# A PSUM bank of its own for decay sums, key products and pair transposes in a chunked delta-rule attention kernel

**Trace summary.** The page is one execution under the profiler, slowest core; times in us unless marked ns, Lnnn a source line. Parts: engine busy times, 40 slices in busy tenths (PEclk is TensorE's granted clock), DMA queues, the critical chain, the costliest instruction groups (busy, mean ns, idle before and its releaser), DMA issues. The chain is left out here.

```text
span 1214.6 us, 29460 instructions; the slowest of 8 cores (1208.2 to 1214.6 us)
## 1 busy us (share of the span) xinstructions
PE 1103.7 (91%) x10292; PEld 956.2 (79%) x10292; DVE 917.5 (76%) x1974; ACT 880.2 (72%) x2370; POOL 675.9 (56%) x748
## 2 busy tenths in 40 slices
PE   3677799999999999999999999999999988589998
PEld 3455678888888888888888888888888876378887
DVE  3647688888888888888898988888888854243444
ACT  3367778888888888888888888888888853244441
POOL 3134446666565656666555566556666543269772
PEclk9969899999999999999999999999999988789999
DMA  3100000000000000000000000000000001024300
GB/s 68 45 9 10 10 11 15 15 23 21 17 24 19 19 19 19 19 19 19 24 23 18 20 20 19 19 19 20 19 10 11 10 19 53 17 87 156 104 1 18
DMA packets 38559, 33.06 MB, mean 27 GB/s; under 512 B 5264, under 2 KB 34192, under 8 KB 38416
## 3 DMA queue, kind: packets, MB, share of 16 engines
q1 hardware_dynamic: 37440, 31.08, 8.9%
q10 hardware_dynamic: 976, 0.10, 0.1%
HBM read 30.65 MB, written 0.52 MB: 26 GB/s over the span
## 5 line engine op out<-in xcount | busy, mean ns | idle before, releaser
L1119 DVE SCALAR_TENSOR_TENSOR at_conv<-bank,conv_w,at_conv 128x511 f32<-128x511 f32 x336 | 249.9, 744 | 27.4 <-ACT at_conv L924 17.1
L692 PE MATMUL bank<-x_s,w_s 128*128 128x512 f32 (+1 forms) x768 | 200.6, 396 | 13.3 <-DVE at_conv L1119 11.5
L692 PEld LDWEIGHTS bank<-x_s,w_s 128*128 128x128 f32 x768 | 135.5, 195 | 39.8 <-DVE at_conv L1119 9.7
L1311 POOL TENSOR_SCALAR_AFFINE_SELECT at_spread<-tab_g 128x1024 fp32r<-128x1024 f32 x64 | 76.1, 1190 | 103.2 <-PE bank L742 103.2
L1016 ACT ACTIVATE at_inv<-bank 128x512 f16<-128x512 f32 x160 | 96.3, 602 | 36.8 <-PE bank L801 34.7
L1179 DVE TENSOR_TENSOR at_x_l<-bank,level_mask 128x512 f16<-128x512 f32 x128 | 88.3, 690 | 36.5 <-PE bank L782 36.3
L823 PE MATMUL bank<-at_resid_r,at_inv_t 128*128 128x128 f32 x512 | 105.2, 292 | 4.0 <-DVE at_resid_r L1208 2.2
L1353 POOL TENSOR_TENSOR at_k_dec<-at_k_tok,at_last_decay 128x256 f32<-128x256 f32 x128 | 78.8, 620 | 43.5 <-PE bank L823 43.5
L924 ACT ACTIVATE at_conv<-bank,conv_w 128x512 f32<-128x512 f32 x112 | 76.9, 686 | 33.5 <-PE bank L692 33.0
L795 PE MATMUL bank<-at_inv_h,at_x_l 128*128 128x64 f16 x1536 | 79.8, 196 | 19.0 <-ACT at_x_l L1036 12.2
L1021 ACT ACTIVATE at_inv_h<-bank 128x512 f16<-128x512 f32 x160 | 96.4, 602 | 0.0
(11 more groups left out here) (187 smaller groups left out, 3006.5 us busy)
## 6 DMA issues: line engine op xcount, KB each, us to landing
w_raw<-in_w_proj SPq DMA_DIRECT2D x60, 128.0 KB, 2.6
moe_w_raw<-in_w SPq DMA_DIRECT2D x14, 512.0 KB, 4.7
at_w_o<-in_w_out SPq DMA_DIRECT2D x16, 256.0 KB, 2.7
w_raw<-in_w_proj SPq DMA_DIRECT2D x15, 256.0 KB, 3.1
moe_wo_raw<-in_wo SPq DMA_DIRECT2D x7, 512.0 KB, 5.7
w_raw_first<-in_w SPq DMA_DIRECT2D x2, 512.0 KB, 6.0
w_raw<-in_w_proj SPq DMA_DIRECT2D x1, 768.0 KB, 6.5
pre_x_pre<-in_x SPq DMA_DIRECT2D x1, 512.0 KB, 6.7
```

The source lines that it names most:

```text
L692: last = mm(a_bank(name, g)[:, 0:cols.stop - cols.start], w_s[:, a, kt, w_cols(j)], x_s[:, b, kt, cols], start=(n == 0), stop=(n == KT * 3 ...
L1119: tap = nc.vector.scalar_tensor_tensor(rows, ahead, weight, rows, ALU.mult, ALU.add)
```

**Starting point.**

| | before |
|---|---|
| median of 3 runs | 1217.55 us |
| profiled execution, its time | 1216.65 us |
| profiled execution, span of its slowest core | 1214.6 us |
| TensorE busy (matmul) | 1103.7 us, 91% |
| VectorE busy | 917.5 us, 76% |
| ScalarE busy | 880.2 us, 72% |
| GpSimd busy | 675.9 us, 56% |
| DMA, mean of the span | 27 GB/s |

**Computes.**

```python
# one chip, batch 4, sequence 1024, width 256; L0_attn_ref of the reference, cut
mixed = hidden_states @ W_qkv            # then a causal convolution of 4 taps and silu; split into q, k, v
z = (hidden_states @ W_z)
beta = jax.nn.sigmoid(hidden_states @ W_b)
g = -jnp.exp(A_log) * jax.nn.softplus(hidden_states @ W_a + dt_bias)
q = _l2norm(q) * DK ** (-0.5)            # 16 heads of 128, each serving two of the 32 value heads
k = _l2norm(k)
def step(S, inp):                        # scanned over the 1024 positions
    qt, kt, vt, gt, bt = inp
    S = S * jnp.exp(gt)[..., None, None]
    kv_mem = jnp.einsum('bhk,bhkv->bhv', kt, S)
    delta = (vt - kv_mem) * bt[..., None]
    S = S + kt[..., None] * delta[:, :, None, :]
    o = jnp.einsum('bhk,bhkv->bhv', qt, S)
    return (S, o)
gated = core * _silu(z)
gated = gated * jax.lax.rsqrt(jnp.mean(gated * gated, axis=-1, keepdims=True) + EPS) * norm_w
out = gated.reshape(Bb, Ll, VAL_DIM) @ W_out
# then x = layernorm(x + out), a routed mixture of 8 experts (2 of 8 per token), and a second layernorm
```

**Patch.** Decay sums, key products (kk), query products (qk) and pair transposes share one PSUM bank, which they use in turn; the inversion's levels keep three banks, and the chunk chains get two where they had three. The f16 operands of the inversion (b_h, inv, inv_h) are doubled, one copy for even groups and one for odd. The decay mask, before an affine_select on GpSimd over the exponentiated decays, becomes a product on TensorE: an identity times a constant of -30000 below the diagonal is summed ahead of the log decays, so that the exponential gives zero there. The state update after the last own chunk of each head, which nothing reads, is left out (F_sw1 and F_key1 of the half 1). All four orders are new.

```diff
@@ -73,38 +73,38 @@
...
-        B_q2/0:1 F_ks1/1:1 L_ks1/1:1 B_x2/0:1 O_qm0/1:1 B_q3/0:1 A_p2/1:1 B_x3/0:1 A_p3/1:1 B_q4/0:1 F_w01/1:1
-        L_w01/1:1 B_x4/0:1 L_bw1/1:1 F_bw1/1:1 B_q5/0:1 L_cw1/1:1 A_b0/1:1 F_cw1/1:1 D_0/1:1 B_x5/0:1 L_sw1/1:1
-        O_qm1/1:1 B_kk/1:1 L_w00/0:0 D_1/1:1 A_b1/1:1 F_ks0/0:0 L_bw0/0:0 A_p0/0:0 L_cw0/0:0 A_t2/1:1 O_out/0:1
-        L_sw0/0:0 B_qk/1:1 A_p1/0:0 L_ks1/0:0 B_t2/1:1 A_p2/0:0 B_q0/1:1 A_t0/0:0 F_w00/0:0 F_sw1/1:1 B_x0/1:1
-        F_bw0/0:0 L_w01/0:0 B_q1/1:1 A_p3/0:0 B_x1/1:1 F_cw0/0:0 L_bw1/0:0 B_q2/1:1 F_sw0/0:0 L_cw1/0:0 B_x2/1:1
-        F_ks1/0:0 O_gt/1:1 B_q3/1:1 O_qm0/0:0 B_x3/1:1 F_w01/0:0 A_b0/0:0 B_q4/1:1 L_sw1/0:0 B_x4/1:1 F_bw1/0:0
-        A_t3/1:1 B_q5/1:1 F_cw1/0:0 L_ks0/1:0 D_0/0:0 A_p0/1:0 F_sw1/0:0 B_x5/1:1 A_t2/0:0 D_1/0:0 B_kk/0:0 O_qm1/0:0
-        F_ks0/1:0 L_w00/1:0 A_z/0:0 A_p1/1:0 F_w00/1:0 L_bw0/1:0 O_out/1:1 B_t2/0:0 A_t3/0:0 L_cw0/1:0 F_bw0/1:0
-        B_q0/0:0 A_z/1:0 B_x0/0:0 F_cw0/1:0 A_t0/1:0 B_q1/0:0 L_sw0/1:0 F_sw0/1:0 B_x1/0:0 O_gt/0:0 A_t1/1:0
+        O_gt/0:1 B_x1/0:1 L_w01/1:1 A_t1/1:1 B_q2/0:1 O_qm0/1:1 F_w01/1:1 B_x2/0:1 A_p2/1:1 B_q3/0:1 L_bw1/1:1
+        F_bw1/1:1 B_x3/0:1 L_cw1/1:1 D_1/1:1 B_q4/0:1 L_sw1/1:1 F_cw1/1:1 A_p3/1:1 B_x4/0:1 A_b0/1:1 F_ks0/0:0
+        O_qm1/1:1 B_q5/0:1 B_kk/1:1 B_x5/0:1 A_p1/0:0 L_w00/0:0 A_b1/1:1 F_w00/0:0 L_bw0/0:0 A_p0/0:0 L_cw0/0:0
+        F_bw0/0:0 L_sw0/0:0 B_t2/1:1 L_ks1/0:0 O_out/0:1 B_q0/1:1 A_t2/1:1 F_cw0/0:0 B_qk/1:1 L_w01/0:0 B_x0/1:1
+        F_sw0/0:0 A_p2/0:0 B_q1/1:1 L_bw1/0:0 F_ks1/0:0 A_t0/0:0 B_x1/1:1 L_cw1/0:0 D_0/0:0 B_q2/1:1 A_p3/0:0 O_gt/1:1
+        L_sw1/0:0 B_x2/1:1 A_b0/0:0 F_w01/0:0 O_qm0/0:0 D_1/0:0 F_bw1/0:0 B_q3/1:1 L_ks0/1:0 F_cw1/0:0 A_t3/1:1
+        A_p0/1:0 F_sw1/0:0 L_w00/1:0 B_x3/1:1 A_t2/0:0 F_ks0/1:0 B_q4/1:1 L_bw0/1:0 B_kk/0:0 B_x4/1:1 A_t3/0:0
+        O_qm1/0:0 F_w00/1:0 A_z/0:0 L_cw0/1:0 B_q5/1:1 F_bw0/1:0 A_p1/1:0 F_cw0/1:0 L_sw0/1:0 B_x5/1:1 B_t2/0:0
+        O_out/1:1 B_q0/0:0 L_ks1/1:0 A_z/1:0 F_sw0/1:0 B_x0/0:0 A_t0/1:0 D_0/1:0 B_q1/0:0 F_ks1/1:0
...
@@ -124,6 +124,11 @@
...
+FRONT_BANK_USES = ["D_0", "D_1", "B_kk", "B_qk", "B_t2"]
+BANK_GROUPS = [(A_BANK_USES, 2), (FRONT_BANK_USES, 1), (C_BANK_USES, 2)]
+BEFORE_FIRST = -30000.0
...
@@ -505,10 +510,11 @@
...
-        b_h = sb("b_h", [P, UNITS, P], F16)
+        b_h = sb("b_h", [P, 2, UNITS, P], F16)
+        below = sb("below", [P, HALF, P], F16)
...
-        inv = sb("inv", [P, UNITS, P], F16)
-        inv_h = sb("inv_h", [P, UNITS, P], F16)
+        inv = sb("inv", [P, 2, UNITS, P], F16)
+        inv_h = sb("inv_h", [P, 2, UNITS, P], F16)
...
@@ -523,14 +529,15 @@
...
-        bank_a, bank_b, bank_c = psum[0:2], psum[2:5], psum[5:8]
+        bank_a, bank_b, front, bank_c = psum[0:2], psum[2:5], psum[5], psum[6:8]
...
+        front_table = bank_table(FRONT_BANK_USES, 1)
...
-        x_filled, after_rounded = sem("x_filled"), sem("after_rounded")
+        x_filled, after_rounded, below_made = sem("x_filled"), sem("after_rounded"), sem("below_made")
...
@@ -600,6 +607,10 @@
...
+        def updates(kind, chunks):
...
+            return chunks - chunks // CH if kind == OWN and chunks > 0 else chunks
...
@@ -678,6 +695,11 @@
...
+            def wait_front_bank(name, on):
+                before = front_table[use_key(name, on)][1]
+                if before:
+                    wait(pe, *front_reader(*before))
...
@@ -735,35 +757,36 @@
...
             def decay_sums(p):
...
-                    wait(pe, *((x_ready[LEVELS - 1], g), (inv_ready[LEVELS - 2], g))[p])
-                    out = bank_b[p][:].rearrange("p (u i) -> p u i", u=HALF)
+                        wait(pe, below_made, 1)
+                    wait_front_bank(f"D_{p}", g)
+                    out = front[:].rearrange("p (u i) -> p u i", u=HALF)
+                    mm(out, consts["ident_h"][:], below[:], start=True, stop=False)
                     for i in range(2):
-                        last = mm(out, after_r[:], spread[:, i], start=(i == 0), stop=(i == 1))
+                        last = mm(out, after_r[:], spread[:, i], start=False, stop=(i == 1))
...
             def key_products(g):
...
-                wait(pe, inv_t_ready[LEVELS - 1], g)
+                wait_front_bank("B_kk", g)
...
-                    last = mm(bank_b[2][:, b * P:(b + 1) * P], keys, keys, start=True, stop=True)
+                    last = mm(front[:, b * P:(b + 1) * P], keys, keys, start=True, stop=True)
...
             def query_products(g):
...
-                wait(pe, decay_ready[0], g + 1)
+                wait_front_bank("B_qk", g)
...
-                    last = mm(bank_b[0][:, b * P:(b + 1) * P], kT[:, g % SLOTS, b, :], qT[:, g // KINDS % 2, b, :],
+                    last = mm(front[:, b * P:(b + 1) * P], kT[:, g % SLOTS, b, :], qT[:, g // KINDS % 2, b, :],
...
             def transpose_pairs(g):
...
-                wait(pe, decay_ready[1], g + 1)
+                wait_front_bank("B_t2", g)
...
-                    last = nc.tensor.transpose(bank_b[1][:].bitcast(F16)[:, u * P:(u + 1) * P], inv_h[:, u, :],
+                    last = nc.tensor.transpose(front[:].bitcast(F16)[:, u * P:(u + 1) * P], inv_h[:, g % 2, u, :],
...
@@ -773,14 +796,13 @@
...
             def level_q(l):
...
-                        wait(pe, decay_ready[0], g + 1)
-                        wait(pe, m_ready, (g + 1) // KINDS)
+                        wait(pe, x_ready[LEVELS - 1], g)
...
-                        last = mm(bank_b[0][:, u * P // 2:(u + 1) * P // 2], b_h[:, u, :],
-                                  even_blocks(inv[:, u, :], s), start=True, stop=True)
+                        last = mm(bank_b[0][:, u * P // 2:(u + 1) * P // 2], b_h[:, g % 2, u, :],
+                                  even_blocks(inv[:, g % 2, u, :], s), start=True, stop=True)
...
@@ -789,16 +811,17 @@
...
             def level_x(l):
...
-                    if l:
-                        wait(pe, inv_t_ready[l - 1], g + 1)
+                    wait(pe, *((inv_t_ready[l - 1], g + 1) if l else (inv_t_ready[LEVELS - 1], g)))
...
-                                  odd_blocks(inv_h[:, u, :], s), start=True, stop=True)
+                                  odd_blocks(inv_h[:, g % 2, u, :], s), start=True, stop=True)
...
+                    if l == 0:
+                        wait(pe, inv_ready[LEVELS - 2], g)
...
-                        last = mm(bank_b[1][:, u * P // 2:(u + 1) * P // 2], inv_h[:, u, :],
+                        last = mm(bank_b[1][:, u * P // 2:(u + 1) * P // 2], inv_h[:, g % 2, u, :],
...
@@ -808,7 +831,10 @@
...
             def key_state(name):
...
-                    wait(pe, state_ready[OWN if on.at > CH else PRE], on.head * CH + (on.at - 1) % CH + 1)
+                    if on.at > CH:
+                        wait(pe, state_ready[OWN], updates(OWN, on.n))
+                    else:
+                        wait(pe, state_ready[PRE], on.head * CH + on.at)
...
@@ -992,19 +1019,20 @@
...
             def decays(p):
...
-                        last = copy(decay[:, u, :], bank_b[p][:, i * P:(i + 1) * P], ACT.Exp,
+                        last = copy(decay[:, u, :], front[:, i * P:(i + 1) * P], ACT.Exp,
...
             def round_b(g):
...
-                wait(act, q_done[LEVELS - 1], g)
-                copy(b_h[:], b_t[:, g % SLOTS], ACT.Copy).then_inc(b_rounded, 1)
+                wait(act, q_done[LEVELS - 1], g - 1)
+                copy(b_h[:, g % 2], b_t[:, g % SLOTS], ACT.Copy).then_inc(b_rounded, 1)
...
             def store_pairs(g):
...
-                copy(flat(inv[:]), bank_b[1][:].bitcast(F16), ACT.Copy).then_inc(pair_inv, 1)
+                wait(act, q_done[LEVELS - 1], g - 1)
+                copy(flat(inv[:, g % 2]), front[:].bitcast(F16), ACT.Copy).then_inc(pair_inv, 1)
...
@@ -1013,11 +1041,11 @@
...
             def store_level(l):
...
-                        copy(even_blocks(inv[:], s), bank_b[1][:].rearrange(shaped, u=UNITS, s=s),
+                        copy(even_blocks(inv[:, g % 2], s), bank_b[1][:].rearrange(shaped, u=UNITS, s=s),
...
-                    new = inv_h[:] if l < LEVELS - 1 else inv_t[:, g % SLOTS]
+                    new = inv_h[:, g % 2] if l < LEVELS - 1 else inv_t[:, g % SLOTS]
...
@@ -1158,15 +1186,17 @@
...
             def key_matrix(g):
...
-                wait(dve, decay_masked, g + 1)
+                wait(dve, decay_ready[0], g + 1)
+                wait(dve, decay_ready[1], g + 1)
...
-                scaled_products(b_t[:, g % SLOTS], bank_b[2]).then_inc(kk_scaled, 1)
+                scaled_products(b_t[:, g % SLOTS], front).then_inc(kk_scaled, 1)
...
-                wait(dve, decay_masked, g + 1)
+                wait(dve, decay_ready[0], g + 1)
+                wait(dve, decay_ready[1], g + 1)
...
-                scaled_products(m_t[:, g // KINDS % 2], bank_b[0]).then_inc(m_ready, 1)
+                scaled_products(m_t[:, g // KINDS % 2], front).then_inc(m_ready, 1)
...
@@ -1256,6 +1286,8 @@
...
```

(66 more changed lines are left out.)

**Forecast.** The prediction took TensorE to bound the kernel, so only its work and idle time count. It summed +11 us work, -10 us idle time and -10 us hidden gaps to -9 us, giving 1208 us, range 1190 to 1226 us.

**Outcome.** The edit saved 1.6% of the run time.

The kernel after takes 1196.04 us where the kernel before takes 1217.07 us: the ratio is 0.9836, with a 95% interval of 0.9821 to 0.985, 20 us or 1.6% faster. Here and in all that follows, comparisons leave out executions in which one die had a lower granted clock (three of the six after, up to 1303 us), and since the profiled execution after is one of them, the traces are read on core 1, which lies on its undisturbed die.

What follows compares the result with a forecast made beforehand.

Steps and rivals of the forecast that it cites:

- +11 us of work: TensorE: one added product per decay sum, +16 us (13 to 22), less the last own chunk's state products, -5 us.
- -10 us of visible idle time: TensorE in steady attention: half of some 20 us idle over 800 us goes, as groups stop waiting for inversion levels.
- -10 us of hidden gaps: TensorE in attention: starts delayed behind waits, hidden in busy time, give 10 us more, about 1% of that part.
- the mask's leaving GpSimd: GpSimd, 24.1 us in 640 us: taken from an engine 61% busy, pays by itself only through the key-product chain's latency.
- That TensorE bounds the kernel: Where the change acts, TensorE is busy 390.17 of 400 us, so only its work and idle time count.
- The mask's product: TensorE: one 512-column product added per decay sum, 64 in all at 0.25 us, +16 us (13 to 22).
- The last state update: TensorE: the last own chunk's state product of each head removed, 32 products at 0.16 us, -5 us.
- a decay sum's 0.35 us against a projection's 0.25 us: TensorE's time per product in the two groups, read as showing that busy time also hides starts delayed behind a wait.
- The strongest way to the other side: Chunk chains on two banks, not three: half a microsecond on three uses per head ends near 1235 us; slower 0.30.
- half of the waits: Chunk chains on two banks: at half the assumed returning wait, the kernel would end near 1223 us.

**Why the prediction was right about the side and wrong about the size.**

The forecast was 1208 us, 9 us faster, by a sum of +11 us of work, -10 us of visible idle time and -10 us of hidden gaps. The time came out near 1196 us, 20 us faster, inside the stated range of 1190 to 1226 us; the side was right and the size short by half. The step that failed is that sum: it has no term for the fill of the pipeline, which brought 10.8 us, it put the hidden gaps at 10 us where they came to 17, and it took the mask's leaving GpSimd for next to nothing where in the new order 13 to 14 us hang on it.

**The main cause of the gain** is the new order of the parts, which works only together with the rest of the change, the mask's move off GpSimd included. A bank of its own for the front of a group and doubled inversion operands let the PRE group of the next head enter the inversion while the OWN group ahead is still in its levels (6.3 us ahead of its even half, where it was 6.4 to 9.7 us behind). TensorE's stalls fell from 7.7 to 6.1 us a head, its work rose by 0.5 us, and the head went from 58.27 to 57.19 us. Neither pays without the other: with the order of before on the new banks the kernel took 1440 to 1452 us, and with the new order and the new banks on single operands 1258.32 us. With all of it but the mask, which stayed an affine_select on GpSimd, it took 1210.19 us: the short fill was there (first output at 203.7 us), but a head took 57.98 us, so that of the 1.1 us gained a head 0.8 us hang on the mask. That the new order can't stand on the shared banks at all was not run. It follows from the lists: the first decay sum of a PRE group now stands ahead of B_q2 of the OWN group before it, and on a shared bank it would wait for that group's last level, which stands behind it.

**That TensorE bounds the kernel, so that only its work and its idle time count,** was half right. TensorE was 97.5% busy, yet the kernel before without 0.4 us of products a head kept its head of 58.3 us. Waits between in-order engines take part in the pace (with one VectorE update held for 0.8 us, a head grew by 0.8 us while TensorE's work fell); a busy share near 100% doesn't say that work is the limit where short matmuls cover the gaps. The loop that sets 58.27 us I didn't find; shortening the path from decays to B, with the mask on TensorE in the kernel before, did not shorten the head (58.5 us).

**Work, +11 us forecast.** The mask's product was put at 0.25 us; a decay sum's part grew by 0.15 us from first to last matmul start, 0.6 us a head and 10 us in all, not 16. The last state update was put at 32 products of 0.16 us, but 0.16 us is the price of one record, and these are 64 matmul records, 2 for each f32 product; they came to 0.4 us a head, 6 to 7 us, not 5. Net, a head's work rose by 0.5 us with small changes elsewhere, 8 us in all. The error was to price a matmul by its group's busy time over its count, which is not its pace: TensorE's groups overlap, and in ten heads they add up to 736 us of a union of 568 us. For the same reason a decay sum's 0.35 us against a projection's 0.25 us was no sign of hidden gaps, as the prediction read it: its second product starts 0.30 us behind the first, and the second of a projection 0.23 to 0.32 us. The gaps were there, but that row didn't show them; that a term for them stood in the sum was in part luck.

**Idle time and hidden gaps, -20 us forecast.** The stalls fell by 1.6 us a head, 25 us over 16 heads: -8 us visible (1.4 to 0.9 us a head), the rest hidden. The step was right in kind, and the hidden part is the larger one, -17 us and not -10. (Counted over the 13 heads between the first and the 27th output add alone, work and stalls come to +6.5 and -20.8 us, the -14 us measured there; the fill and the end are beside them.) Nor are the stalls all one thing: besides the two groups in flight, VectorE's small updates are rid of 1.8 us a head of being held up by GpSimd. With the mask back on GpSimd one of them is held for 0.8 us a head again, and the head is as much longer; what the others are worth was not separated.

**What the prediction left out is the fill.** Half of the measured gain, 10.8 us of 20, comes before the first output: the first groups enter the inversion at 61.3, 90.5, 116.7 and 141.8 us and not at 62.7, 94.7, 123.3 and 153.6 us. The sum took the stretch to 170 us as unchanged. With the new order the fill stays short even with single operands (141.0 us for the fourth group) or with the mask on GpSimd (141.8 us); with the order of before it is long in every kernel (150.8 us to 164.8 us). So the fill comes with the new order, on the new banks; which of its moves does it, was not separated. The granted clock has a small part in it: from 62 to 142 us it was 0.85 on average after and 0.82 before, with TensorE busy for 64.6 and 58.5 us of the 80.

**And the end gives part of it back.** From the 27th of the 32 output adds to the last, after takes 89.1 us where before took 84.4 us; on the other three cores of the die it is 4.5 to 7.8 us longer. The last 45 us of attention, before and then after:

```profile
1011.30:1056.30 45.00, 32.75 (x148) 26.18 (x146) 14.53 (x40) 11.83 (x42) 14.14 (x17) 0.78 0.00 1
```

```profile
991.10:1036.10 45.00, 31.00 (x130) 24.38 (x129) 12.14 (x32) 10.71 (x39) 11.68 (x14) 0.73 0.00 0
```

No engine but TensorE is busy for over a third of this time, with one chain of chunks left; it does fewer matmuls in the same 45 us, at a mean granted clock of 0.73 and not 0.78, a mix of full and half clock (2.4 and 1.2 GHz). On core 3 the last 43 us have 0.72 against 0.80. With fewer matmuls left beside the chain (130 against 148), less seems left to fill its gaps. The share of the clock in the 4.7 us and that of the order weren't separated.

**The mask's leaving GpSimd was judged to pay by the latency of the path to B alone.** In the kernel before it pays nothing that shows (0.15%, two runs). In the kernel after it is worth 13 to 14 us: with the mask back on GpSimd the kernel took 1210.19 us and the head 57.98 us, with less work on TensorE. The path to B isn't the reason. Once a head the select meets a tiny VectorE update, which then takes 1.03 us and not 0.21, and behind it VectorE, and TensorE that waits for it, stay 0.83 us late. The same select is free in one order and costly in the other.

**The strongest way to the other side, two chain banks,** was the right danger, and far larger than priced: in the kernel before, two banks alone cost 193 us (1412.83 us, ratio 1.1586). The prediction's own figures for it don't add up, either: 1217 us, 11 us of work and half a microsecond on three uses a head, 24 us, make 1252 us and not 1235, and half of the waits 1240 us and not 1223. The new order brings the chains' added stalls down to 1.0 us a head, 16 us in all, which the levels' -1.75 us and the A parts' -0.65 us outweigh.

**What to carry to other kernels.**

With in-order engines, a buffer and the order of work are one change: price a freed bank by the order that it permits, and don't expect it to pay, or a removed bank to be cheap, in the old order. Read TensorE's limit from start to start of its matmuls along its list, since its busy share hides gaps shorter than a matmul's latency; and take a little work out of the kernel before, to see whether it is work that sets the pace. Price the fill and the end of a pipeline apart from its steady part: here they moved by 11 and 5 us of a net 20. And look at what an instruction off the critical path holds up while it runs: what the select's leaving GpSimd was worth lay in one VectorE instruction a head.
